# Context loads and residual stores on ScalarE's own DMA queue, a double context buffer, and new orders of work for five engines

**Profile.** One profiled execution on the slowest core, in us unless ns is written; L12 is line 12 of the kernel. 1 busy time (PEld: TensorE's weight loads), 2 busy tenths in 40 slices (PEclk: granted clock), 3 DMA queues, 4 the chain that ended last, 5 costly groups with the idle time before them and its releaser, 6 DMA issues. The chain is left out here.

```text
span 1110.2 us, 25521 instructions
## 1 busy us (share of the span) xinstructions
PE 935.3 (84%) x9797; PEld 779.4 (70%) x9797; DVE 712.3 (64%) x1878; ACT 487.5 (44%) x835; POOL 431.2 (39%) x600
## 2 busy tenths in 40 slices
PE   2378898989899998889888761699999999999996
PEld 2255777777777776767767541588988888898986
DVE  8247777788777877787877642465455655555463
ACT  2134555565545555555645320343344444433342
POOL 4011222233334434343433356126454735545472
PEclk8589999999999999999999965799999999999999
DMA  9723524243434444343434224141432606052422
GB/s 319 259 43 67 86 56 89 57 92 81 93 79 95 92 83 97 78 96 73 101 67 97 51 55 143 39 133 18 136 93 59 147 5 152 7 145 44 108 33 26
DMA packets 182067, 99.74 MB, mean 90 GB/s; under 512 B 137586, under 2 KB 176823, under 8 KB 180816
## 3 DMA queue, kind: packets, MB, share of 16 engines
q1 hardware_dynamic: 169680, 83.69, 30.6%
q0 software_dynamic: 12288, 14.69, 7.6%
HBM read 37.41 MB, written 29.62 MB: 60 GB/s over the span
## 5 line engine op out<-in xcount | busy, mean ns | idle before, releaser
L1024 PE MATMUL o_bank<-w_hi,g_hi 128*128 128x256 f32 x512 | 149.0, 291 | 11.3 <-DVE g_lo L1132 11.3
L1052 ACT ACTIVATE act_out<-h_bank,b_now 128x512 f32<-128x512 f32 x128 | 87.1, 688 | 151.9 <-PE h_bank L1007 139.8
L1024 PE MATMUL o_bank<-w_hi,g_lo 128*128 128x256 f32 x512 | 144.9, 283 | 0.0
L1024 PE MATMUL o_bank<-w_lo,g_hi 128*128 128x256 f32 x512 | 144.8, 283 | 0.0
L1093 POOL TENSOR_TENSOR w_lo<-w_raw,w_hi 128x2048 fp32r<-128x2048 f32 x15 | 69.1, 4608 | 139.5 <-ACT w_hi L1065 79.4
L1130 DVE CAST g_hi<-act_out 128x512 fp32r<-128x512 f32 x128 | 87.0, 680 | 49.6 <-ACT act_out L1052 49.4
L1104 POOL DMA_INDIRECT out<-yw,token x64 | 105.3, 1645 | 15.8 <-issue 15.7
L1024 PEld LDWEIGHTS o_bank<-w_hi,g_hi 128*128 128x128 f32 x512 | 97.1, 190 | 16.4 <-DVE g_lo L1132 16.2
L1007 PE MATMUL h_bank<-xT_hi,w_hi 128*128 128x512 f32 x256 | 101.7, 397 | 2.6 <-issue 2.6
L1007 PE MATMUL h_bank<-xT_lo,w_hi 128*128 128x512 f32 x256 | 101.7, 397 | 0.0
L1007 PE MATMUL h_bank<-xT_hi,w_lo 128*128 128x512 f32 x256 | 101.5, 396 | 0.0
(11 more groups left out here) (206 smaller groups left out, 2456.7 us busy)
## 6 DMA issues: line engine op xcount, KB each, us to landing
w_raw<-in_L_ffn_W SPq DMA_DIRECT2D x16, 1024.0 KB, 8.0
expert_rows<-r_xn SPq DMA_DIRECT2D x8, 1040.0 KB, 17.6
rows<-expert_rows SPq DMA_DIRECT2D x16, 520.0 KB, 4.4
ctx_now<-in_ctx SPq DMA_DIRECT2D x32, 128.0 KB
out<-x_all SPq DMA_DIRECT2D x32, 128.0 KB, 2.5
x_all<-in_x SPq DMA_DIRECT2D x1, 3968.0 KB, 16.2
expert_rows<-r_xn,r_sidx POOLq DMA_INDIRECT x64, 2.5
b_t<-in_L_ffn_b SPq DMA_DIRECT2D x1, 1024.0 KB, 10.3
```

The costliest lines, as they stand in the source:

```text
L1024: mm = pe.matmul(o_bank[r % 2][:, 0:DIM], l[:, m, r * P:(r + 1) * P], w[:, m, :], start=k == 0, stop=k == 3 * MT - 1)
L1052: a.activation(act_out[m % 2][:], h_bank[m % 4][:], ACT.Gelu, bias=b1_now[:, m:m + 1]).then_inc(gelu_s, 1)
```

**Timings so far.**

| | before |
|---|---|
| median of 3 runs | 1115.31 us (1111.9 to 1117.69) |
| profiled execution | 1112.18 us, span 1110.2 us, mean granted clock 0.941 |
| busy over the span: PE, DVE, ACT, POOL | 935.3, 712.3, 487.5, 431.2 us |
| PE busy, 61 to 250 us | 161.85 of 189 us, granted clock 0.97 |
| PE busy, 250 to 430 us | 163.57 of 180 us, granted clock 0.98 |
| PE busy, 430 to 620 us | 167.33 of 190 us, granted clock 0.99 |
| PE busy, 620 to 660 us | 26.69 of 40 us, granted clock 0.80 |
| PE busy, 660 to 1110 us (most of it the experts) | 395.46 of 450 us, granted clock 0.94 |

**Computes.**

```python
x = x + self_attention(layernorm(x))            # 16 heads, quantized weights, biases
x = x + cross_attention(layernorm(x), ctx)      # 16 heads, RoPE on q and k
x = x + moe(layernorm(x))                       # 8 experts, top 2, capacity 1024, hidden 1024, exact gelu

def cross_attention(query, ctx):
    q, k, v = query @ Wq.T, ctx @ Wk.T, ctx @ Wv.T
    q, k = rope(q), rope(k)
    y = softmax(q @ k.T / sqrt(16)) @ v         # per head
    return y @ Wo.T
```

**Modification.** ScalarE issues the context loads (`load`) and the residual stores (`keep`) on its own queue; SyncE keeps only the two transposing DMAs per turn. The context has two buffers and a semaphore for each. All five lists are new: other lags, and another order within a turn. The norm statistics of layer a wait until the ones before have been read. An unused identity matrix is dropped.

```diff
--- before.py
+++ after.py
@@ -98,27 +98,27 @@
 
 
 PE_ORDER = order_of("""
-    a2.turn_max_b c3.project_qk a2.columns_b c4.rows_b a1.project_v a2.weigh c4.turn_max_b a1.rows_a
-    c4.columns_b c3.project_v a2.turn_back c4.weigh a1.turn_max_a a2.turn_o a1.columns_a c4.turn_back
-    a2.project_out c4.turn_o c3.rows_a a1.rows_b a0.turn_x r5.turn c4.project_out c3.turn_max_a a0.project_qk
-    c2.turn_x r5.logits r6.rank c3.columns_a
+    c4.rows_b a1.project_v a2.weigh c4.turn_max_b c3.project_v c4.columns_b a2.turn_back a1.rows_a c4.weigh
+    a2.turn_o a1.turn_max_a c4.turn_back a2.project_out c4.turn_o a1.columns_a c3.rows_a a0.turn_x r5.turn
+    c4.project_out c3.turn_max_a r5.logits a1.rows_b c3.columns_a c2.turn_x r6.rank a0.project_qk
+    a1.turn_max_b c2.project_qk a1.columns_b
 """)
 ACT_ORDER = order_of("""
-    a4.turned_o a3.exp_a c6.turned_o a2.split_x r8.gate r7.turned c4.split_x a2.split_qk c5.exp_a a3.exp_b
-    a2.split_v c4.split_qk a3.take_o c5.exp_b c4.split_v c3.split_ctx c5.take_o
+    c5.exp_a r8.gate a2.split_qk c8.keep a3.exp_b a2.split_v c4.split_qk a3.take_o c5.exp_b c4.split_v
+    c3.split_ctx c5.take_o a3.turned_o c2.load c5.turned_o a2.exp_a r6.turned a1.split_x c3.split_x
 """)
 DVE_ORDER = order_of("""
-    r6.top r6.which r7.ranks a2.turned_max_b a1.split_qk c3.rotate c4.max_b a0.norm_stats a0.norm_aggr
-    c4.turned_max_b c3.split_qk r5.norm_stats a1.max_a r5.norm_aggr r6.which_float a2.invert a2.normalize
-    a1.turned_max_a r6.one_hot r7.rank_of r5.norm_apply a0.norm_apply r6.chosen r6.total c4.invert
-    c4.normalize r7.limit a2.residual r7.place c3.max_a a0.split_x c2.norm_stats c2.norm_aggr c3.turned_max_a
-    c4.residual c2.norm_apply a1.max_b r5.logits c2.split_x
+    a1.norm_aggr c5.turned_max_b r7.which_float c4.split_qk a0.norm_stats r8.limit a3.invert r7.one_hot
+    r7.chosen a3.normalize r8.place a2.max_a r6.norm_apply a2.turned_max_a c5.invert c5.normalize r7.total
+    a1.norm_apply a3.residual c3.norm_stats c3.norm_aggr c4.max_a c3.norm_apply c4.turned_max_a c5.residual
+    r6.logits a1.split_x r6.top a2.max_b r6.which r7.ranks c3.split_x r5.norm_stats r5.norm_aggr
+    a2.turned_max_b r7.rank_of a1.split_qk c3.rotate c4.max_b
 """)
 POOL_ORDER = order_of("""
-    r7.gates r6.gap a0.norm r5.norm c2.norm c2.split_ctx r7.scatter c2.rotate
+    r6.gap a0.norm r5.norm c2.split_ctx c2.norm r7.scatter r6.gates c2.rotate
 """)
 SP_ORDER = order_of("""
-    c3.load a2.turn c7.keep c4.turn
+    c5.turn a2.turn
 """)
 MAX_LAG = max(lag for order in (PE_ORDER, ACT_ORDER, DVE_ORDER, POOL_ORDER, SP_ORDER) for _, lag, _ in order)
 
@@ -177,11 +177,10 @@
         score = {s: [banks4[s][:, i, :] for i in range(2)] for s in "ac"}
         work = {s: [banks4[s][:, 2 + i, :] for i in range(2)] for s in "ac"}
 
-        ctx_now = sb("ctx_now", [P, KT * P])
+        ctx_now = sb("ctx_now", [P, 2, KT * P])
         empty_token = sb("empty_token", [P, CAP // P], I32)
         token_of = sb("token_of", [P, BATCH])
         first_token = sb("first_token", [P, BATCH], I32)
-        ident16 = sb("ident16", [P, P], F16)
         identb = sb("identb", [P, P], BF16)
         sel_head = sb("sel_head", [P, HALF, P], BF16)
         before = sb("before", [P, P], BF16)
@@ -240,7 +239,7 @@
 
 
         s_first, s_rest = sem("x_first_loaded"), sem("x_rest_loaded")
-        s_ctx = sem("ctx_loaded")
+        s_ctx = [sem(f"ctx{i}_loaded") for i in range(2)]
         s_w = [sem(f"w{i}_loaded") for i in range(8)]
         s_const = sem("tables_loaded")
         s_bias = sem("bias_loaded")
@@ -483,9 +482,9 @@
                              ACT.Copy).then_inc(v["xT_hi"], 1)
 
             def split_ctx():
-                e.wait_ge(s_ctx, 16 * b + 16)
+                e.wait_ge(s_ctx[b % 2], 16 * (b // 2 + 1))
                 reuse(e, v["v_ps"], b)
-                e.activation(t["xT_hi"][:, 1].rearrange("p j q -> p (j q)"), ctx_now[:], ACT.Copy).then_inc(v["ctx_hi"], 1)
+                e.activation(t["xT_hi"][:, 1].rearrange("p j q -> p (j q)"), ctx_now[:, b % 2], ACT.Copy).then_inc(v["ctx_hi"], 1)
 
             def twice(ap):
                 return ap.rearrange("p (h d) -> p h d", d=HDIM).unsqueeze(2).broadcast_to([P, HEADS, 2, HDIM])
@@ -524,7 +523,17 @@
                 reuse(e, v["y_ps"], b)
                 e.activation(t["oT"][:].rearrange("p j q -> p (j q)"), wk[1][:, 0:DIM], ACT.Copy).then_inc(v["oT"], 1)
 
-            return dict(split_x=split_x, split_ctx=split_ctx, split_qk=split_qk, split_v=split_v, exp_a=lambda: exps(0),
+            def load():
+                reuse(e, v["ctx_lo"], b - 1)
+                if b > 1:
+                    e.wait_ge(s_ctx[b % 2], 16 * (b // 2))
+                e.dma_start(ctx_now[:, b % 2], ctx[b]).then_inc(s_ctx[b % 2], 16)
+
+            def keep():
+                after(e, v["x_out"], b)
+                e.dma_start(out[b * SEQ:(b + 1) * SEQ, :], xb(b)).then_inc(s_kept, 16)
+
+            return dict(load=load, keep=keep, split_x=split_x, split_ctx=split_ctx, split_qk=split_qk, split_v=split_v, exp_a=lambda: exps(0),
                         exp_b=lambda: exps(1), take_o=take_o, turned_o=turned_o)
 
         def act_route(e, b):
@@ -550,6 +559,8 @@
                     e.wait_ge(s_first, 16)
                     if not (isinstance(b, int) and b == 0):
                         e.wait_ge(s_rest, 16)
+                if s == "a":
+                    reuse(e, v["ln_stats"], b)
                 ln_dve_stats(e, ch, t, v, b, None if s == "a" else ev["a"]["x_out"])
 
             def norm_apply():
@@ -709,7 +720,7 @@
 
             def split_ctx():
                 after(e, v["ctx_hi"], b)
-                e.tensor_tensor(t["xT_lo"][:, 1].rearrange("p j q -> p (j q)"), ctx_now[:],
+                e.tensor_tensor(t["xT_lo"][:, 1].rearrange("p j q -> p (j q)"), ctx_now[:, b % 2],
                                 t["xT_hi"][:, 1].bitcast(F32).rearrange("p j q -> p (j q)"),
                                 ALU.subtract).then_inc(v["ctx_lo"], 1)
 
@@ -748,10 +759,6 @@
         def sp_layer(e, s, b):
             v = ev[s]
 
-            def load():
-                reuse(e, v["ctx_lo"], b)
-                e.dma_start(ctx_now[:], ctx[b]).then_inc(s_ctx, 16)
-
             def turn():
                 after(e, v["qk_lo"], b)
                 reuse(e, v["st_b"], b - 1)
@@ -759,11 +766,7 @@
                 e.dma_start_transpose(T[s]["qkT"][:, b % 2].rearrange("p n g q -> p (n g) q"),
                                       T[s]["qk"][:].rearrange("p n h c d -> p (n h c d)")).then_inc(s_turned[s][b % 2], 16)
 
-            def keep():
-                after(e, v["x_out"], b)
-                e.dma_start(out[b * SEQ:(b + 1) * SEQ, :], xb(b)).then_inc(s_kept, 16)
-
-            return dict(load=load, turn=turn, keep=keep)
+            return dict(turn=turn)
 
         def turns(eng, order, layer, route, chain=None):
 
...
```

More of the change, by code:

```diff
@@ L813, in _ @@
             e.tensor_copy(empty[:, :, TOKEN], empty_token[:]).then_inc(s_zeros, 1)
-            for m in (ident, ident16, identb, sel_head):
+            for m in (ident, identb, sel_head):
                 e.memset(m[:], 0.0)
@@ L818, in _ @@
             ch.link(e.iota(iota8_int[:], pattern=[[1, EXPERTS]], base=0, channel_multiplier=0))
-            for m in (ident, ident16, identb):
+            for m in (ident, identb):
                 e.affine_select(out=m[:], in_=m[:], compare_op=ALU.not_equal, fill=1.0, base=0,
```

**Predicted.** TensorE was taken to set the pace in attention. 1115 us, less 35 for the turned rows and 5 for the normalized rows, plus 12 set against them, gave about 1087 us, between 1068 and 1114.

**After the run.** Run time went down by 3.2%.

| | before | after |
|---|---|---|
| median | 1114.6 us (4 runs) | 1078.53 us (4 runs, 1077.51 to 1081.8) |
| profiled execution, span | 1112.18, 1110.2 us | 1077.96, 1075.0 us |
| ratio to before, 95% interval | | 0.968 (0.965 to 0.971) |
| PE busy over the span | 935.3 us (84%) | 930.8 us (87%) |

The kernel became 36 us faster; 1087 us was predicted.

The account below looks back on a forecast made before the run.

Parts of the forecast that it names:

- What bounds the stage: Attention's 32 turns: TensorE sets the pace, busy 492.8 of 559 us; most of the remaining 66 us are two recurring waits.
- The wait for the turned rows: Self layer's query and key rows in attention: ScalarE's split starts 1.2 us earlier each turn, saving 35 of 36.6 us.
- The condition under that term: Self layer in attention: TensorE's work between the query and key projection and the use of its rows stays about the same.
- The normalized rows: Cross layer in attention: VectorE's residual, statistics and normalization with only one maximum among them give back 5 of 14.8 us.
- The price of 12 us: Attention, 12 us lost: less slack for cross layer's transposition, weighing closer to its exponential, store sharing DMA engines with self layer's transposition.
- The strongest rival, contention of two queues: Attention: second-queue loads and stores slow both transpositions from 4.4 to 6.0 us, kernel about 1140 us; chance of slower 0.11.
- the stretch behind the last transposition: The tail of routing, after attention's turns: it was to move nothing.

**Why the prediction was right in its size, and where its steps failed.**

The main cause of the gain is the order of the lists: TensorE no longer comes to two inputs before they are there. With the new lists alone, and every load and store issued by SyncE as before, the kernel took 1074.88 us (0.965 of before, 0.960 to 0.969), no more than the full change with 1078.53 us. With the new queues alone it took 1118.83 us (1.002, 0.998 to 1.005). TensorE's wait for the turned query and key rows of the self layer fell from 36.6 to 9.6 us, and its wait for the normalized rows of the cross layer, 14.8 us, disappeared. Moving just these two things in the old kernel (the use of the turned rows behind about 1.5 us more of other products, and the cross layer's norm right after the residual that feeds it) gave 1087.6 us, 0.975 of before.

- **What bounds the stage.** TensorE was said to set the pace, with some 66 us of idle time in attention. Right. From the second to the last transposition of the self layer, 30 turns, it was busy 15.99 us of an 18.10 us turn before (479.8 of 543.1 us) and 15.74 us of 16.98 us after (472.2 of 509.5 us). The idle time per turn fell from 2.11 to 1.24 us, 26 us in all, most of the gain. The busy time fell by 0.25 us a turn, 8 us. The granted clock does not explain this: it was 0.98 before and 0.99 after, but in the old kernel with the two moves it was 0.99 too, with 16.15 us busy a turn. No run isolates this part.
- **The wait for the turned rows.** The prediction gave 35 us for it, on the ground that ScalarE's split of the rows starts 1.2 us earlier while the work that TensorE has in between stays about the same. In the full change both came as forecast: in the median over the turns the DMA was issued 1.94 us after the projection's end, not 3.08 us, and TensorE's work from there to the use was 6.5 us, not 6.2 us. 27 us of the wait went. Had the DMA been issued at 3.08 us and landed 4.4 us later, TensorE, which now comes to the rows at 6.84 us, would still wait 0.6 us a turn, 20 us in all; by this estimate the early start carries most of the term. The term was sized too large because it went by the median landing. In 8 of the 30 turns the rows were taken up only 6.0 us or so after the issue, 4.9 us in the others, and TensorE waited 1.0 to 1.1 us in each, 8.4 of the 9.6 us that are left. Before, the longest landing in the self layer was 5.3 us; with the new lists it is 6.0 us, and 6.1 us when SyncE issues everything, so the second queue is not the reason. What makes these landings slow is open.
- **The condition under that term.** The early start by itself is neither enough nor needed; it counts only while the work in between stays, which the prediction assumed and which does not come by itself. With the early start in the old order the DMA was issued 2.05 us after the end and the wait stayed at 36.2 us, because the step that had to move ahead of the projection was taken out of the gap: the use came 6.45 us after the projection's end in the median, 7.57 us before. With the late start, 3.08 us, but 8.05 us of products in the gap and not 6.2 us, the wait was 1.2 us. What counts is the balance of the two sides: the delay of the result against the work placed before its use.
- **The normalized rows.** The reason given, that VectorE's list puts only one maximum into the chain from residual to normalization, was right; the term was too small. 5 of 14.8 us were counted, all of it went, and on the kernel with more work in the gap the early norm alone was worth 17 us (1104.79 to 1087.6 us).
- **The price of 12 us.** The three reasons given for it cost little: the cross layer's turned rows 1.0 us more (3.8 to 4.8 us), the weighing hardly a wait, and the store next to the transposition nothing that shows, as the median landing is 4.4 us as before and the slow landings come with either queue; one of them, at 125 us, stands ahead of the first store (140.6 us). The price was there in other places, and larger: 11.8 us for ScalarE's copy of the weighed sums, and 7.1 us more for the self layer's maximum (1.7 to 8.8 us). The copy stands behind the cross layer's query and key cast in both lists, but TensorE now asks for it right before the turned rows and no longer behind them, where the old wait had given it time.
- **The sum.** It came to -28 us, and -36 us were measured, partly by luck. The first term was 8 us too large, the second 10 us too small, the price 8 us too small. The profiled spans differ by 35 us: 26 us of idle time and 8 us of busy time in the 30 turns and 5 us at the two ends of attention, less 3 us that the experts' part took longer. Busy time and the ends were in no term; the stretch behind the last transposition, said to move nothing, gave 2.6 us.
- **The strongest rival, contention of two queues**, with 1140 us, is refuted by the two kernels that each made one half of the change: ScalarE issuing the loads and stores with the old lists took 1118.83 us, against 1116.16 us for the old kernel on the same chip. The Trainium skill, "DMA: Bandwidth & Descriptors", section "Issuing engines are not separate DMA queues", says that DMAs of all issuing engines run on the same 16 DMA engines, and that another issuer saves only the time it takes to start them. These runs agree: the transposing DMAs of the self layer landed after 4.4 us in the median in each of them, and with the old lists they were issued 3.08 us after the projection's end with the stores on SyncE's queue and 3.09 us with the stores on ScalarE's.
- **How sharp the balance is.** In the new kernel with one transposition put back behind the projection, 1117.04 us, the whole gain was lost. That run had been expected to show the late DMA, and showed something else: the wait for that DMA was 10.8 us, and 26.3 us were lost at the next product, which followed its input's transposition too closely. That stall hides the late DMA.

Not settled is where the last 9 us between the two moved groups (1087.6 us) and the full change come from. They are not in TensorE's waits: with the two moves it was idle 1.07 us a turn, less than the 1.24 us of the full change, although a new wait of 9.6 us for the turned maximum of the cross layer stands there, which the full change avoids by a value projection in between. In the profiled executions 7 us lie in the 30 turns, where the time counted as busy was 16.15 us a turn against 15.74 us, and 3 us in the experts' part, whose code is the same.

**What to carry to other kernels.**

For each input that the pacing engine waits for, write down two numbers from the trace: the delay from its producer's end, and the work that stands in the pacing engine's list until the use; as long as the work is the smaller of the two, the engine waits for the difference, and a step that is moved ahead of the producer no longer counts as work in between. Look at the slow cases of the delay too, not at its median alone: here the slack of 0.5 us covered a landing of 4.4 us and not one of 6.0 us. After removing a wait, look in the same list for pairs of producer and consumer that the move has put next to each other, since much of the gain can be lost there (35 us of wait removed, 17 us of new waits, and 10 us gained in the median of the kernel). Before moving DMA issues to another engine, look for a wait behind that queue; here there was none, and the move gave 1.002 of the time before (0.998 to 1.005).

**What the runs showed of the hardware.**

Taking loads and stores off the queue that issues the transposing DMAs did not make these land sooner: in the self layer 4.4 us in the median with both on SyncE, 4.4 us with ScalarE issuing the others, with the old lists and with the new ones. The longest went with the lists: 5.3 and 5.6 us with the old ones, 6.1 and 6.0 us with the new ones. The issues of the stores were shorter on ScalarE. The first two lines are SyncE's in the kernel before, right behind a transposing DMA; the third is ScalarE's after the change (start, length of the issue):

```profile
294.77 0.92 SPq L764 DMA_DIRECT2D out<-x_all  x1
...
313.97 0.57 SPq L764 DMA_DIRECT2D out<-x_all  x1
```

```profile
310.19 0.35 ACTq L534 DMA_DIRECT2D out<-x_all  x1
```

The store landed after 2.5 us in the median from SyncE and after 1.7 us from ScalarE. The lists are not the reason: with the new lists and SyncE as issuer it took 2.8 us, with the old lists and ScalarE 1.7 us. No engine waited for a store in attention, and the kernel's time did not change by it.
